# Edge counts carried as an extra row beside the per-node sums, in place of a counting matmul with its own factors

## The chip, the cores and the metric

One core of a Trainium2 chip runs the whole program in one launch. The metric is the device time of the execution in microseconds, lower is better. Matrix products run on TensorE (PE in the profile, its weight loads on PEld), elementwise work on VectorE (DVE), ScalarE (ACT) and GpSimd (POOL). SyncE (SP) issues most DMAs.

## The reference, cut to what matters

```python
h = _leaky(edge_attr @ Wm1.T + bm1)          # 106250 edges, 5 -> 128
h = _leaky(h @ Wm2.T + bm2)
msg = h @ Wm3.T + bm3
aggr = segment_sum(msg, dst, num_segments=6250)
cat = concatenate([x, aggr], axis=-1)        # 6250 nodes, 256 features
nrm = layernorm(cat) * ln_g + ln_b
u = _leaky(nrm @ Wu1.T + bu1)
u = _leaky(u @ Wu2.T + bu2)
return _layernorm(x + u @ Wu3.T + bu3)
```

The edges come sorted by their node `dst`. The kernel sums `h` by node first and multiplies by `Wm3` afterwards, so `bm3` has to be added once for each edge of a node. That is why it needs a count of edges per node.

## The kernel before, in words

**Start.** DMAs bring in the edge attributes, the node numbers and the weights. VectorE works out where each group of edges begins; GpSimd splits the attributes in three bf16 parts, which SyncE stores to DRAM (`parts_dram`) and loads back as `a54`. The weights of the first layer go the same way: VectorE splits them (`wpart`, semaphore `wsplit`), the ScalarE queue stores them (L400) and loads them back as `w54` (L404), and TensorE's first matmul of the loop (L889) needs both `w54` and `a54`. GpSimd zeroes `accT`, the sums by node: 128 features on the partitions, the nodes along the row.

**Edge loop.** 104 turns of 1024 edges, in pieces of eight turns. Each engine runs the same software pipeline: in step s it works on turns s to s-4. In TensorE's step stand, in this order, layer 2 of turn s-2 (L898, sixteen f32 instructions, and L903, eight), layer 1 of turn s (L889, two of 512 columns), the strip sums of turn s-3 (L918: `h2` and a column of ones against a one-hot of the node within a strip of 32 nodes, 16 instructions, result 128 strip nodes x 129), and the node sums of turn s-4 (`node_sums`: L930, and the count L933). Between them ScalarE takes the strip sums out of PSUM as `d_sb` (L426), GpSimd splits them into three bf16 parts `d_part` (L569 to L576), and L930 multiplies the three parts with `oh2`, the one-hot of the strip node within a window of 96 nodes. VectorE adds the 128 x 96 result to `accT` (L723, `add_turn`). The counts take a way of their own: VectorE makes two factors, `ohp` (L709, node number modulo 128) and `cq` (L711, node number over 128, times the count in column 128 of `d_sb`), and L933 multiplies them and accumulates in PSUM bank 7 over all turns. VectorE makes `oh2` (L708) and, for turn s-2, the one-hot of the strips (L700) and the second leaky ReLU (L689) as well.

**Semaphores around the change.** L918 waits for `onehot_ready`, `h2_ready`, `d_ready` and `acc_done`; L930 waits for `d_split` and `pick_ready`; L723 waits for `l2_done` and `d_ready`; L426 waits for `l2_done` and `cnt_done`.

**End of the loop.** VectorE waits for the last add and the last count matmul, copies the counts from PSUM to `cnt` (L742) and releases `edges_done`. TensorE then starts `product_msg(0)` (L978, `accT` times `Wm3`, one tile of nodes), VectorE takes statistics of `x` (L779) and forms the messages, product plus count times `bm3` (L789). The node stage follows: 49 tiles of 128 nodes in 13 steps, a software pipeline again.

## Time and profile before

| | |
|---|---|
| median of 3 runs | 528.73 us (528.43 to 530.5) |
| profiled execution | 527.9 us, its span 526.1 us |
| edge loop | roughly 20 to 370 us of the span |
| node stage | from there to the end |

The span runs from the first to the last instruction of the profiled execution; its own time is a little longer, and the median of the timed runs lies 2.63 us above the span. All positions in microseconds below count from the start of the span.

### The profile page before, as it was taken

How to read it: one execution, taken by the hardware profiler on the slowest of the kernel's cores; microseconds unless marked ns; L12 is line 12 of the kernel's file. 1: busy time of each engine (PE TensorE's matmuls, PEld its weight loads, DVE VectorE, ACT ScalarE, POOL GpSimd, SP SyncE). 2: the span in 40 equal slices, each digit the busy share in tenths (PEclk: the TensorE clock that was granted, in tenths of full speed). 3: DMA queues.
4: the chain of work that ended last, by engine and by line, in shares of the span. 5: the costliest groups of instructions: out<-in, count | busy, mean ns of one | idle time of the engine just before them, and what ended most of it. 6: DMA issues, size and time to landing. Idle time of an engine off the chain costs nothing.

```text
span 526.1 us, 16623 instructions
## 1 busy us (share of the span) xinstructions
PE 482.1 (92%) x5386; PEld 359.9 (68%) x5386; DVE 432.4 (82%) x1123; ACT 342.3 (65%) x636; POOL 312.4 (59%) x612
## 2 busy tenths in 40 slices
PE   0399999999999999999999999997799999999982
PEld 0288888888888888888888888885655555565441
DVE  4579999999999999999999999998657677667652
ACT  0277767676767676767676767674377777777752
POOL 5748585858585858585858585555254454554531
PEclk9999999999999999999999999999599999999997
DMA  3632613131313131313131316210000000100001
GB/s 102 214 73 71 198 36 116 34 116 34 116 34 116 34 116 34 116 34 116 34 116 34 116 34 181 85 33 1 1 6 21 22 20 22 40 22 21 20 21 39
DMA packets 41083, 34.11 MB, mean 65 GB/s; under 512 B 3647, under 2 KB 39291, under 8 KB 41059
## 3 DMA queue, kind: packets, MB, share of 16 engines
q1 hardware_dynamic: 40203, 33.56, 21.1%
q10 hardware_dynamic: 856, 0.27, 0.2%
q8 instruction: 11, 0.18, 0.1%
q14 instruction: 13, 0.11, 0.1%
HBM read 19.11 MB, written 14.71 MB: 64 GB/s over the span
## 4 chain that ended last, share of the span: by engine, by line
PE 73%; DVE 9%; ACT 6%; POOL 5%; issue 3%; DMA 3%; SPq 0%; DVEq 0%; POOLq 0%
PE ps L898 38%; PE ps L918 11%; PE ps L903 7%; PE ps L1011 5%; PE ps L930 5%; PE ps L889 4%; PE ps L999 3%; POOL yrstd L612 3%; ACT o_sb L494 2%; DVE u L686 2%; ACT nrm L472 2%; DVE ybn L822 2%; ACT z L465 2%; DVE bn L779 1%; DVE y L816 1%
## 5 line engine op out<-in xcount | busy, mean ns | idle before, releaser
L898 PE MATMUL ps<-w2t,h 128*128 128x128 f32 x1664 | 212.9, 282 | 0.2
L898 PEld LDWEIGHTS ps<-w2t,h 128*128 128x128 f32 x1664 | 195.4, 193 | 2.5 <-issue 1.2
L416 ACT ACTIVATE relu<-ps 128x512 f32<-128x512 f32 x208 | 112.9, 595 | 104.8 <-PE ps L903 104.8
L689 DVE SCALAR_TENSOR_TENSOR h<-ps,relu 128x512 f32<-128x512 f32 x208 | 134.0, 686 | 25.3 <-ACT relu L416 23.7
L412 ACT ACTIVATE h<-ps 128x1024 f32<-128x1024 f32 x104 | 106.0, 1019 | 2.7 <-PE ps L889 2.7
L569 POOL TENSOR_TENSOR d_part<-d_sb,zero_pc 128x128 bf16<-128x128 f32 x104 | 45.1, 434 | 92.0 <-ACT d_sb L426 88.9
L918 PE MATMUL ps<-h,onehot 128*32 128x129 f32 x1664 | 67.5, 279 | 2.4 <-DVE accT L723 2.3
L700 DVE TENSOR_TENSOR onehot<-iota,dst_rel 128x256 f32<-128x256 f32 x104 | 66.2, 637 | 1.1 <-issue 1.0
L711 DVE TENSOR_SCALAR cq<-iota,node_q,d_sb 128x49 bf16<-128x49 f32 x104 | 59.1, 568 | 0.9 <-ACT d_sb L426 0.9
L918 PEld LDWEIGHTS ps<-h,onehot 128*32 128x32 f32 x1664 | 39.6, 109 | 29.5 <-issue 29.5
L686 DVE SCALAR_TENSOR_TENSOR u<-z 107x512 f32<-107x512 f32 (+3 forms) x52 | 35.3, 696 | 24.3 <-ACT z L465 22.9
L889 PE MATMUL ps<-a,w 54*128 54x512 bf16 x208 | 39.9, 380 | 13.8 <-DMA a<-parts_dram 12.7
L574 POOL TENSOR_TENSOR d_part<-d_rest,zero_pc 128x128 bf16<-128x128 f32 x104 | 47.3, 455 | 8.1
L571 POOL TENSOR_TENSOR d_rest<-d_sb,d_part 128x128 f32<-128x128 f32 x104 | 44.6, 429 | 8.2
L576 POOL TENSOR_TENSOR d_part<-d_rest,d_part 128x128 bf16<-128x128 f32 x104 | 44.6, 429 | 8.2
L999 PE MATMUL ps<-u,wu 107*86 107x512 f32 (+1 forms) x104 | 45.3, 579 | 2.5 <-DVE u L686 2.5
L709 DVE TENSOR_SCALAR ohp<-iota,node_p 128x128 bf16<-128x128 f32 x104 | 46.8, 450 | 0.0
L999 PE MATMUL ps<-nrmT,wu 128*107 128x512 f32 (+1 forms) x104 | 45.2, 580 | 0.3 <-ACT nrmT L456 0.3
L903 PE MATMUL ps<-w,a 54*128 54x128 bf16 x832 | 41.3, 219 | 0.0
L930 PE MATMUL ps<-oh,d_part 128*128 128x96 bf16 x312 | 31.4, 210 | 2.4 <-POOL d_part L576 2.4
L999 PEld LDWEIGHTS ps<-u,wu 107*86 107x86 f32 x104 | 15.1, 160 | 25.3 <-issue 22.8
L609 POOL TENSOR_TENSOR yrstd<-ymv,eps 128x4 f32<-128x4 f32 (+1 forms) x13 | 2.6, 198 | 49.8 <-DVE ymv L827 49.8
(84 smaller groups left out, 607.0 us busy)
## 6 DMA issues: line engine op xcount, KB each, us to landing
parts_dram<-ea_part SPq DMA_DIRECT2D x39, 288.0 KB, 2.7
a<-parts_dram SPq DMA_DIRECT2D x104, 108.0 KB
out<-o_sb SPq DMA_DIRECT2D x11, 256.0 KB, 2.2
ea_sb<-in_ea SPq DMA_DIRECT2D x13, 192.0 KB, 3.2
gdst<-in_dst_g SPq DMA_DIRECT2D x1, 416.0 KB
dst_sb<-in_dst_t SPq DMA_DIRECT2D x1, 416.0 KB, 5.2
wu<-in_wu1t SPq DMA_DIRECT2D x1, 214.0 KB
base_b<-base_dram SPq DMA_DIRECT2D x1, 208.0 KB, 3.0
```

Of the source, the lines that this page charges most:

```text
L412: act.activation(h1[:, j % 2, :, :], ps[:, 0:2, :], ACT.Relu, scale=1.0 - SLOPE).then_inc(h1_ready, 1)
L416: act.activation(relu2[:, j % 2, g, :], ps[:, z2_bank(j, g), :], ACT.Relu, scale=1.0 - SLOPE)\
L574: pool.tensor_tensor(d_part[:, j % 2, 1, :], d_rest[:, j % 2, :], zero_pc[:, 0:D], ALU.add).then_inc(d_step, 1)
L689: return dve.scalar_tensor_tensor(out=out_, in0=z, scalar=SLOPE, in1=relu, op0=ALU.mult, op1=ALU.add)
L700: dve.tensor_tensor(onehot[:, j % 2, :, :], iota[:, 0:SW].unsqueeze(1).to_broadcast([P, TT, SW]), dst_rel[:, bass.ds(i * TT, TT)].unsqueez ...
L711: dve.tensor_scalar(cq[:, j % 2, :], iota[:, 0:NT], node_q[:, bass.ds(i, 1)], d_sb[:, j % 2, D:W], ALU.is_equal, ALU.mult).then_inc(pick_r ...
L889: pe.matmul(ps[:, g, :], w54[part(g), 0, :], a54[part(g), j // 2, e0:e0 + GE], start=True, stop=True).then_inc(s1_done, 1)
L898: pe.matmul(ps[:, z2_bank(j, g), t * P:(t + 1) * P], h1[:, j % 2, g, t * P:(t + 1) * P], w2t[:, :], start=t == 0, stop=False, skip_group_c ...
L903: last = pe.matmul(ps[:, z2_bank(j, g), t * P:(t + 1) * P], a54[part(g), j // 2, e0:e0 + P], w54[part(g), 1, :], start=False, stop=True, s ...
L918: last = pe.matmul(ps[c * SW:(c + 1) * SW, 4, 0:W], onehot[:, j % 2, t, :], h2[:, j % 2, t, 0:W], start=n == 0, stop=n == TT // STRIPS - 1)
L930: last = pe.matmul(ps[:, 4, BY_NODE:BY_NODE + TW], d_part[:, j % 2, p, :], oh2[:, j % 2, :], start=p == 0, stop=p == 2)
L999: last = pe.matmul(ps[0:rows, bank + m, 0:n], w[:, k, m * rows:(m + 1) * rows], act_in[:, k, 0:n], start=k == 0, stop=k == 1)
```

## The change

The column of ones moves from the end of `h2` to its front, so the strip sums have the count in column 0 and the 128 features in columns 1 to 128. GpSimd rounds all 129 columns to bf16 in its first step and goes on with the features alone. TensorE's count matmul and the two factors go. In their place stands a fourth matmul behind the three of the node sums: its weights are columns 0 to 127 of the first part, so the first row of its result is the count by node, and it goes to the 96 PSUM columns beside the sums. One add of VectorE takes both blocks into `acc`, which now has two planes; partition 0 of plane 1 holds the counts. GpSimd zeroes plane 0 as before, ScalarE plane 1. At the loop's end SyncE copies the counts from the one partition to 49 partitions of `cnt_t`, TensorE transposes that into PSUM, and VectorE copies it to `cnt`. `product_msg(0)` stands before the transpose and doesn't wait for the counts. Four conversions of node numbers at the start go with the factors. (Edits of the general branch, which these inputs don't take, are left out.)

```diff
-        d_part = sb("d_part", [P, 2, 3, D], BF16)
-        ohp = sb("ohp", [P, 2, P], BF16)
-        cq = sb("cq", [P, 2, NT], BF16)
-        accT = sb("accT", [P, NB * WIN])
+        d_part = sb("d_part", [P, 2, 3, WH], BF16)
+        acc = sb("acc", [P, 2, NB * WIN])
+        cnt_t = sb("cnt_t", [NT, P])
...
                 load_x(2)
+                sp.wait_ge(acc_done, TURNS)
+                sp.dma_start(cnt_t[:, :], acc[0:1, 1, 0:NT * P]).then_inc(cnt_in, 16)
...
             act.wait_ge(b2row_zero, 1)
             act.dma_start(b2row[DE:R, :], bm2.rearrange("(a p) -> a p", a=1)).then_inc(b2row_in, 16)
+            act.wait_ge(consts, 1)
+            for n in range(NB):
+                act.activation(acc[:, 1, n * WIN:(n + 1) * WIN], iota[:, :], ACT.Copy, scale=0.0).then_inc(acc_zero, 1)
             act.wait_ge(wsplit, 6)
...
                     if has(5):
-                        act.wait_ge(cnt_done, i - 1)
+                        act.wait_ge(d_split, i - 1)
...
-            pool.memset(h2[:, :, :, D:W], 1.0).then_inc(ones_ready, 1)
+            pool.memset(h2[:, :, :, 0:1], 1.0).then_inc(ones_ready, 1)
...
-                    pool.tensor_tensor(d_part[:, j % 2, 0, :], d_sb[:, j % 2, 0:D], zero_pc[:, 0:D], ALU.add).then_inc(d_step, 1)
+                    if not (isinstance(i, int) and i < 2):
+                        pool.wait_ge(l2_done, i - 1)
+                    pool.tensor_tensor(d_part[:, j % 2, 0, 0:W], d_sb[:, j % 2, 0:W], zero_pc[:, 0:W], ALU.add).then_inc(d_step, 1)
...
-            dve.tensor_scalar(node_pi[:, :], node_i[:, :], P - 1, None, ALU.bitwise_and).then_inc(rel_step, 1)
-            dve.tensor_scalar(node_qi[:, :], node_i[:, :], 7, None, ALU.logical_shift_right).then_inc(rel_step, 1)
-            dve.tensor_copy(node_p[:, :], node_pi[:, :]).then_inc(rel_step, 1)
-            dve.tensor_copy(node_q[:, :], node_qi[:, :]).then_inc(rel_step, 1)
...
-                    leaky_sum(h2[:, j % 2, GT * g:GT * (g + 1), 0:D], ps[:, z2_bank(j, g), :].rearrange("p (t f) -> p t f", t=GT),
+                    leaky_sum(h2[:, j % 2, GT * g:GT * (g + 1), 1:W], ps[:, z2_bank(j, g), :].rearrange("p (t f) -> p t f", t=GT),
...
-                        dve.wait_ge(cnt_done, i - 1)
-                    dve.tensor_scalar(oh2[:, j % 2, :], iota[:, 0:TW], rel2[:, bass.ds(i, 1)], None, ALU.is_equal)
-                    dve.tensor_scalar(ohp[:, j % 2, :], iota[:, 0:P], node_p[:, bass.ds(i, 1)], None, ALU.is_equal)
-                    dve.wait_ge(d_ready, i + 1)
-                    dve.tensor_scalar(cq[:, j % 2, :], iota[:, 0:NT], node_q[:, bass.ds(i, 1)], d_sb[:, j % 2, D:W],
-                                      ALU.is_equal, ALU.mult).then_inc(pick_ready, 1)
+                        dve.wait_ge(l2_done, i - 1)
+                    dve.tensor_scalar(oh2[:, j % 2, :], iota[:, 0:TW], rel2[:, bass.ds(i, 1)], None, ALU.is_equal)\
+                        .then_inc(pick_ready, 1)
...
-                    dst = accT[:, bass.ds(at, TW)]
-                    dve.tensor_tensor(dst, ps[:, 4, BY_NODE:BY_NODE + TW], dst, ALU.add).then_inc(acc_done, 1)
+                    dst = acc[:, :, bass.ds(at, TW)]
+                    dve.tensor_tensor(dst, ps[:, 4, BY_NODE:BY_NODE + 2 * TW].rearrange("p (a n) -> p a n", a=2), dst, ALU.add)\
+                        .then_inc(acc_done, 1)
...
-                dve.wait_ge(cnt_done, TURNS)
+                dve.wait_ge(cnt_done, 1)
                 dve.tensor_copy(cnt[:, :], ps[:, 7, 0:NT]).then_inc(edges_done, 1)
...
-                        last = pe.matmul(ps[:, 4, BY_NODE:BY_NODE + TW], d_part[:, j % 2, p, :], oh2[:, j % 2, :],
-                                         start=p == 0, stop=p == 2)
-                    last.then_inc(l2_done, 1)
-                    pe.matmul(ps[:, 7, 0:NT], ohp[:, j % 2, :], cq[:, j % 2, :], start=not has(5), stop=True,
-                              skip_group_check=True).then_inc(cnt_done, 1)
+                        pe.matmul(ps[:, 4, BY_NODE:BY_NODE + TW], d_part[:, j % 2, p, 1:W], oh2[:, j % 2, :],
+                                  start=p == 0, stop=p == 2)
+                    pe.matmul(ps[:, 4, BY_NODE + TW:BY_NODE + 2 * TW], d_part[:, j % 2, 0, 0:D], oh2[:, j % 2, :],
+                              start=True, stop=True).then_inc(l2_done, 1)
...
                 edge_steps(pe, pe_edge_step)
+                pe.wait_ge(acc_done, TURNS)
+                pe.wait_ge(late_in, 16 * N_LATE)
+                product_msg(0)
+                pe.wait_ge(cnt_in, 16)
+                pe.wait_ge(pool_ident, 2)
+                pe.transpose(ps[:, 7, 0:NT], cnt_t[:, :], ident[0:NT, 0:NT]).then_inc(cnt_done, 1)
...
-                if has(2):
+                if has(2) and s > -2:
                     product_msg(s + 2)
```

## Rows read from the trace of the kernel before

**Rows 1.** Chain of work that ended last, share of span by line.

```profile
PE ps L898 38%; PE ps L918 11%; PE ps L903 7%; PE ps L1011 5%; PE ps L930 5%; PE ps L889 4%; PE ps L999 3%; POOL yrstd L612 3%; ACT o_sb L494 2%; DVE u L686 2%; ACT nrm L472 2%; DVE ybn L822 2%; ACT z L465 2%; DVE bn L779 1%; DVE y L816 1%
```

**Rows 2.** Window of 16 turns: us, busy us PE, PEld, DVE, ACT, POOL; clock, DMA.

```profile
173.99:226.40 52.41, 52.40 (x736) 42.80 (x737) 49.22 (x113) 36.39 (x65) 36.68 (x73) 1.00 0.24 75
```

**Rows 3.** Timeline of the first turns: start us, us, instruction, idle before it.

```profile
28.89 0.38 PE L889 MATMUL ps<-a,w 54*128 54x512 bf16 x2
29.19 0.38 PEld L918 LDWEIGHTS ps<-h,onehot 128*32 128x32 f32 x16 [0.26 <-issue]
...
35.05 0.24 DVE L723 TENSOR_TENSOR accT<-ps,accT 128x96 f32 x1
```

**Rows 4.** Timeline, TensorE in one turn from the middle of the loop.

```profile
202.41 0.38 PE L889 MATMUL ps<-a,w 54*128 54x512 bf16 x2
202.71 0.38 PEld L918 LDWEIGHTS ps<-h,onehot 128*32 128x32 f32 x16 [0.27 <-issue]
...
203.29 0.16 PEld L930 LDWEIGHTS ps<-oh,d_part 128*128 128x128 bf16 x3 [0.20 <-issue]
...
203.44 0.19 PE L933 MATMUL ps<-cq,ohp 128*128 128x49 bf16 x1
203.44 0.30 PEld L898 LDWEIGHTS ps<-w2t,h 128*128 128x128 f32 x2
203.46 0.36 PE L898 MATMUL ps<-w2t,h 128*128 128x128 f32 x1
```

**Rows 5.** Instruction groups, VectorE: busy us, mean ns of one, idle before.

```profile
L689 DVE SCALAR_TENSOR_TENSOR h<-ps,relu 128x512 f32<-128x512 f32 x208 | 134.0, 686 | 25.3 <-ACT relu L416 23.7
...
L711 DVE TENSOR_SCALAR cq<-iota,node_q,d_sb 128x49 bf16<-128x49 f32 x104 | 59.1, 568 | 0.9 <-ACT d_sb L426 0.9
...
L709 DVE TENSOR_SCALAR ohp<-iota,node_p 128x128 bf16<-128x128 f32 x104 | 46.8, 450 | 0.0
...
L723 DVE TENSOR_TENSOR accT<-ps,accT 128x96 f32 x104 | 25.4, 244 | 1.9 <-PE ps L930 1.5 <-issue 0.3
...
L816 DVE TENSOR_TENSOR y<-ps,xb 128x512 f32<-128x512 f32 x12 | 8.3, 690 | 18.7 <-PE ps L1011 18.7
```

**Rows 6.** Timeline, from the loop's last turns into the node stage.

```profile
365.13 0.27 DVE L709 TENSOR_SCALAR ohp<-iota,node_p 128x128 bf16<-128x128 f32 x1
...
365.68 0.24 DVE L723 TENSOR_TENSOR accT<-ps,accT 128x96 f32 x1
...
369.94 0.26 DVE L723 TENSOR_TENSOR accT<-ps,accT 128x96 f32 x1 [1.49 <-PE ps L930]
...
370.88 0.29 DVE L779 BATCH_NORM_STATS2 bn<-x_sb 128x6 f32<-128x128 f32 x1 [0.44 <-DVE cnt L742]
371.39 0.35 DVE L789 SCALAR_TENSOR_TENSOR msg<-bm3b,cnt,ps 128x128 f32<-128x128 f32 x1 [0.22 <-PE ps L978]
...
374.83 0.47 PE L989 MATMUL ps<-ident,nrm 128*128 128x128 f32 x1 [0.95 <-ACT nrm L472]
```

**Rows 7.** DMA issues: KB each, median us from issue to landing.

```profile
out<-o_sb SPq DMA_DIRECT2D x11, 256.0 KB, 2.2
...
base_b<-base_dram SPq DMA_DIRECT2D x1, 208.0 KB, 3.0
```

**Rows 8.** Timeline of the start: ScalarE's queue, TensorE's first load in the loop.

```profile
2.94 0.29 ACTq L397 DMA_DIRECT2D b2row<-in_bm  x1
...
12.24 0.29 ACTq L400 DMA_DIRECT2D wparts_dram<-wpart  x1
...
14.96 1.56 ACTq L404 DMA_DIRECT2D w<-wparts_dram  x2
...
17.76 1.28 ACT L412 ACT_TABLE_LOAD   x1 [17.76 <-issue]
...
20.37 0.13 PEld L889 LDWEIGHTS ps<-a,w 54*128 54x128 bf16 x2 [13.19 <-issue]
```

**Rows 9.** Instruction groups, ScalarE.

```profile
L416 ACT ACTIVATE relu<-ps 128x512 f32<-128x512 f32 x208 | 112.9, 595 | 104.8 <-PE ps L903 104.8
```

More of the change, by code:

```diff
@@ L125, in gnn_kernel @@
         d_rest = sb("d_rest", [P, 2, D])
-        d_part = sb("d_part", [P, 2, 3, D], BF16)
-        ohp = sb("ohp", [P, 2, P], BF16)
-        cq = sb("cq", [P, 2, NT], BF16)
-        accT = sb("accT", [P, NB * WIN])
+        d_part = sb("d_part", [P, 2, 3, WH], BF16)
+        acc = sb("acc", [P, 2, NB * WIN])
+        cnt_t = sb("cnt_t", [NT, P])
         cnt = sb("cnt", [P, NT])
-        g_dst = sb("g_dst", [P, 3, TILES], I32)
-        g_dstf = sb("g_dstf", [P, 3, TILES])
-        g_hot = sb("g_hot", [P, 2, WIN])
+        g_dstf = acc[:, 1, 0:3 * TILES].rearrange("p (k t) -> p k t", k=3)
+        g_dst = acc[:, 1, 3 * TILES:5 * TILES].bitcast(I32).rearrange("p (k t) -> p k t", k=2)
+        g_hot = acc[:, 1, 5 * TILES:5 * TILES + WIN]
         g_ohp = sb("g_ohp", [P, P], BF16)
@@ L196, in gnn_kernel @@
         l2_done = sem("l2_done")
+        cnt_in = sem("cnt_in")
         cnt_done = sem("cnt_done")
@@ L558, in _ @@
             for n in range(NB):
-                pool.memset(accT[:, n * WIN:(n + 1) * WIN], 0.0).then_inc(acc_zero, 1)
+                pool.memset(acc[:, 0, n * WIN:(n + 1) * WIN], 0.0).then_inc(acc_zero, 1)
             pool.memset(x_sb[:, NT - 1, :], 0.0).then_inc(x_zero, 1)
@@ L568, in split_strips @@
                     pool.wait_ge(d_ready, i + 1)
-                    pool.tensor_tensor(d_part[:, j % 2, 0, :], d_sb[:, j % 2, 0:D], zero_pc[:, 0:D], ALU.add).then_inc(d_step, 1)
+                    if not (isinstance(i, int) and i < 2):
+                        pool.wait_ge(l2_done, i - 1)
+                    pool.tensor_tensor(d_part[:, j % 2, 0, 0:W], d_sb[:, j % 2, 0:W], zero_pc[:, 0:W], ALU.add).then_inc(d_step, 1)
                     pool.wait_ge(d_step, 3 * i + 1)
-                    pool.tensor_tensor(d_rest[:, j % 2, :], d_sb[:, j % 2, 0:D], d_part[:, j % 2, 0, :], ALU.subtract)\
+                    pool.tensor_tensor(d_rest[:, j % 2, :], d_sb[:, j % 2, 1:W], d_part[:, j % 2, 0, 1:W], ALU.subtract)\
                         .then_inc(d_step, 1)
                     pool.wait_ge(d_step, 3 * i + 2)
-                    pool.tensor_tensor(d_part[:, j % 2, 1, :], d_rest[:, j % 2, :], zero_pc[:, 0:D], ALU.add).then_inc(d_step, 1)
+                    pool.tensor_tensor(d_part[:, j % 2, 1, 1:W], d_rest[:, j % 2, :], zero_pc[:, 0:D], ALU.add).then_inc(d_step, 1)
                     pool.wait_ge(d_step, 3 * i + 3)
-                    pool.tensor_tensor(d_part[:, j % 2, 2, :], d_rest[:, j % 2, :], d_part[:, j % 2, 1, :], ALU.subtract)\
+                    pool.tensor_tensor(d_part[:, j % 2, 2, 1:W], d_rest[:, j % 2, :], d_part[:, j % 2, 1, 1:W], ALU.subtract)\
                         .then_inc(d_split, 1)
@@ L736, in dve_edge_step @@
                         add_turn(s - 4, has)
-                dve.wait_ge(acc_zero, NB)
+                dve.wait_ge(acc_zero, 2 * NB)
                 edge_steps(dve, dve_edge_step)
                 dve.wait_ge(acc_done, TURNS)
-                dve.wait_ge(cnt_done, TURNS)
+                dve.wait_ge(cnt_done, 1)
                 dve.tensor_copy(cnt[:, :], ps[:, 7, 0:NT]).then_inc(edges_done, 1)
             with dve.Else():
-                dve.wait_ge(acc_zero, NB)
+                dve.wait_ge(acc_zero, 2 * NB)
                 dve.tensor_scalar(g_dst[:, 0, :], dst_sb[:, :], P - 1, None, ALU.bitwise_and).then_inc(g_dst_step, 1)
@@ L762, in _ @@
                         n = t * NB + w
-                        dve.tensor_scalar(g_hot[:, 0, :], iota[:, :], float(w * WIN), g_dstf[:, 2, bass.ds(t, 1)],
+                        dve.tensor_scalar(g_hot, iota[:, :], float(w * WIN), g_dstf[:, 2, bass.ds(t, 1)],
                                           ALU.add, ALU.is_equal).then_inc(g_onehot, 1)
                         dve.wait_ge(g_s3_done, n + 1)
-                        dst = accT[:, w * WIN:(w + 1) * WIN]
+                        dst = acc[:, 0, w * WIN:(w + 1) * WIN]
                         dve.tensor_tensor(dst, ps[:, 2, :], dst, ALU.add).then_inc(g_acc_done, 1)
@@ L877, in _, with product_msg @@
             general = pe.value_load(flag[0:1, 0:1], min_val=0, max_val=1)
+            def product_msg(n):
+                nt, t0 = tiles_of(n), from_tile(n)
+                if n >= 1:
+                    pe.wait_ge(msg_ready, n)
+                for t in range(nt):
+                    last = pe.matmul(ps[:, 0, t * P:(t + 1) * P], acc[:, 0, (t0 + t) * P:(t0 + t + 1) * P], w3t[:, :],
+                                     start=True, stop=True)
+                last.then_inc(a2_done, 1)
             with pe.If(general < 1):
@@ L965, in _ @@
                         pe.wait_ge(g_onehot, t * NB + w + 1)
-                        pe.matmul(ps[:, 2, :], h2[:, 0, 0, 0:D], g_hot[:, 0, :], start=True, stop=True)\
+                        pe.matmul(ps[:, 2, :], h2[:, 0, 0, 1:W], g_hot, start=True, stop=True)\
                             .then_inc(g_s3_done, 1)
-            pe.wait_ge(pool_ident, 2)
-            pe.wait_ge(late_in, 16 * N_LATE)
-            pe.wait_ge(edges_done, 1)
-            def product_msg(n):
-                nt, t0 = tiles_of(n), from_tile(n)
-                if n >= 1:
-                    pe.wait_ge(msg_ready, n)
-                for t in range(nt):
-                    last = pe.matmul(ps[:, 0, t * P:(t + 1) * P], accT[:, (t0 + t) * P:(t0 + t + 1) * P], w3t[:, :],
-                                     start=True, stop=True)
-                last.then_inc(a2_done, 1)
+                pe.wait_ge(edges_done, 1)
+                pe.wait_ge(pool_ident, 2)
+                pe.wait_ge(late_in, 16 * N_LATE)
+                product_msg(0)
             def transpose_nrm(s, par):
```

9 lines of the change are left out of this document (2 added, 7 removed).

## The prediction

> **What bounds the kernel now.** I read the chain of waits first: TensorE holds it, with the lines of the edge loop (L898, L918, L903, L930, L889) at nearly two thirds of the span [rows 1]. Then a window of 16 turns from the middle of the loop: in 52.41 us TensorE is busy 52.40 and VectorE 49.22 [rows 2]. Both look full, so the next question is which of the two waits for the other. The instruction groups answer for VectorE: before its second leaky ReLU (L689) it sat idle for 25.3 us in 208 cases, nearly all of it for ScalarE's relu, which comes out of TensorE's layer 2 [rows 5]. So VectorE waits in each turn for work that starts on TensorE.
>
> The timeline answers for TensorE. The only place in a turn where it could wait for VectorE's add is L918 (by `acc_done`). In the middle of the loop L918's first weight load starts 0.30 us after L889 (202.71 against 202.41) [rows 4]. In the first turns the distance is 0.30 us too (29.19 against 28.89), and there no add had run: the first one starts at 35.05 [rows 3]. A gap of the same length with and without the add isn't made by the add. I conclude that the loop goes at TensorE's own pace, 52.41/16 = 3.28 us a turn.
>
> **What the loop loses and gains.** VectorE loses two instructions a turn, 0.45 (`ohp`) and 0.57 us (`cq`). Its add grows from 96 to 192 columns: from 244 ns at 96 to 690 ns for 512 is about 1.07 ns a column, so +0.10 us, 0.34 in all [rows 5]. VectorE is about 0.9 us a turn, 96 us in all, lighter. I price that at 0, since TensorE hides it: the 3.28 us a turn stay. If that reading of the gap is wrong, the price is in the second rival.
>
> TensorE loses the 49-column matmul L933 and gets one of 96 columns with new weights. From the start of L930's loads to L933's start three 96-column steps take 0.15 us, 0.05 each, and L933 is followed by L898 after 0.02 [rows 4]. Counted by columns the new one costs 0.02 to 0.03 us more a turn, 2.1 to 3.1 us in 104 turns. But L898's first weight load starts at 203.44, at the same moment as L933, and the two f32 loads there take 0.30 us together, more than 0.1 us each; L898's first matmul is recorded as 0.36 long because it waits in the array for that load [rows 4]. A preceding matmul of 0.05 us still ends inside the load. So I take 0 and keep 3.1 us as the upper end.
>
> The weights of the three node-sum matmuls now start one bf16 element, 2 bytes, into the row. Three bf16 loads of 128 columns take 0.16 us together, two f32 ones 0.30 [rows 4], so a bf16 load goes about three times as fast, and it hides behind the matmul before it. The trace of before has no load that starts off a 4-byte word. Taking the fast loads as unchanged costs 0; if all three fell back to the f32 pace, they'd cost 3 x 104 x (0.15 - 0.05) = 31 us. I take 0: the nearest rows are the bf16 loads themselves, of the same shape and count. The Trainium skill (TensorE: Matmul & The Clock Gate, Weight-path perf modes) makes the fast load depend on 128 weights, a type other than fp32 and the step between columns, and names no condition on the start. The Trainium skill also says (SBUF — State Buffer, Specifications (TRN2)) that SBUF is read in lines of 16 bytes and that each crossing to a new line pays; no run here shows it, and by that rule alone the shifted loads would touch one line more in each run of columns.
>
> GpSimd's first split step takes 129 columns instead of 128 and gets a wait for `l2_done` two turns back. Behind that wait stand its other three split steps, for which L930 waits, and the next piece's attributes, for which SyncE waits. It costs 0: ScalarE has already waited for the same event before it wrote the `d_sb` that GpSimd needs. GpSimd is busy 36.68 of 52.41 us and ScalarE 36.39, so slightly longer or shifted accesses there hide behind TensorE as well [rows 2].
>
> **The start.** ScalarE now zeroes plane 1, 13 activations of 512 columns, between its DMA issues (free at 2.94 + 0.29 = 3.23) and the store of the split weights at 12.24; its table load of 1.28 us moves there too [rows 8]. The nearest row is 0.595 us for 512 columns [rows 9]: 3.23 + 1.28 + 13 x 0.595 = 12.25, as good as on time. Behind it in the queue stand the store and then the loads of `w54`. Their last issue ends at 14.96 + 1.56 = 16.52; with about 2.7 us to land that is 19.2, and TensorE's first load is at 20.37, held by the attributes [rows 8]. So a slip of 1.1 us is free, and each activation may take 0.68 us before anything moves. From 0 (they go faster in a row) to about 1.7 us late (0.8 us each, hence 13 x 0.205 = 2.7 past the store, less 1.1, rounded up); I take 0. VectorE's four missing conversions give nothing, since TensorE's start hangs on the attributes.
>
> **The end of the loop.** Here I see the cost. Before, the last add ends at 369.94 + 0.26 = 370.20 and the first messages (L789) start at 371.39, 1.19 us later; in between lie the copy of the counts, 0.44 us of waiting and 0.29 of statistics [rows 6]. L789 also had to wait 0.22 us for the product, which now comes earlier.
>
> - The last add ends a bit sooner. In the drain VectorE reached the add at 365.68 and would now reach it at 365.13 in place of `ohp` [rows 6]: 0.55 less the longer add's 0.10 gives 0.45. Off that go another longer add (0.10) and the fourth matmul (about 0.08) in the last turn, and GpSimd's split, which comes next. I take -0.2, between -0.3 and 0.
> - The DMA. SyncE sees the last add, issues, and TensorE waits until 49 x 512 bytes have landed. No row shows a copy inside SBUF. A small store on ScalarE's queue took 14.96 - 12.24 = 2.72 us from its issue to the next issue that waited for it [rows 8]; median landings are 2.2 for the output and 3.0 for a broadcast [rows 7]. I take 2.7, from 2.2 to 3.0.
> - The transpose: 0.47 us for one of 128 x 128 at that place [rows 6]; with 49 columns about 0.4, and 0.05 to wake.
> - Then copy, wait and statistics as before, without the product's 0.22: 0.24 + 0.44 + 0.29 + 0.02 = 0.99.
>
> Sum: -0.2 + 2.7 + 0.45 + 0.99 = 3.94 against 1.19, so +2.75 us. `product_msg(0)` runs under the DMA. Nothing takes up the shift: all later steps (messages, statistics, normalisation, the next product) hang on L789 by data or stand behind it in VectorE's order.
>
> Span 526.1 + 2.75 = 528.85; the median of the runs lies 2.63 us above that span, so 531.5. Half a per cent of 528.73 is 2.64 us, about what a measurement of this kernel can tell from no change (the line is 531.37), and the forecast lies on it.
>
> **Rivals.**
>
> 1. *Short landing* (0.18). The copy stays within the core and writes no DRAM, so it lands in 2.2 us or less, as the output's median [rows 7]. Then the end costs 2.25 or less: 531.0, within half a per cent. Against it: all 25 KB come from one partition. The Trainium skill (DMA: Bandwidth & Descriptors, Anatomy of one DMA) gives a fixed cost of about 2.0 us and calls DRAM the slowest target; by its figure, an estimate, the time would be near 530.8.
> 2. *VectorE did hold TensorE* (0.08). L918's load waits 0.27 us in mid-loop and L930's, which follows on TensorE itself, 0.20 [rows 4]. If the 0.07 beyond are the add's lateness, the lighter VectorE gives 104 x 0.07 = 7.3 us: 524.2, faster. It decides if the gap shrinks by more than 0.05 us a turn; against it stands the same 0.26 before any add [rows 3].
> 3. *The columns count* (0.10). 0.02 to 0.03 a turn: 531.5 + 2.1 to 3.1 = 533.6 to 534.6.
> 4. *Shifted weights load slowly* (0.06). Up to 31 us more, 562; a third of that already gives 542.
> 5. *The start slips* (0.05): up to 1.7 us, 533.2.
>
> **How the numbers follow.** The forecast, an unchanged loop and 2.75 us at the end, gets 0.53: 531.5, from 530.7 to 532.4 by the bounds of landing and drain. It lies on the line, so its chance is split, 0.29 slower and 0.24 within. Slower: 0.29 + 0.10 + 0.06 + 0.05 = 0.50. Within: 0.24 + 0.18 = 0.42. Faster: 0.08. The range from 529.5 to 534.6 takes in rivals 1, 3 and 5, and leaves out 2 and 4, 0.14.
>
> **What will show it.** Right: turns of the loop stay at 3.28 us (16 turns in 52.4), VectorE falls to about 35 of these 52 us with longer waits before L689, L918's gap stays at 0.26 to 0.27. Between the last add and L789 stand some 4.1 us instead of 1.19, most of it the wait for the copy. Wrong: a load of the shifted weights longer than before, a distance from L918 to L898 over 0.75 us, a first loop load of TensorE after 20.4, or a turn that got shorter.

## The result

| | before | after |
|---|---|---|
| median | 529.09 us (528.43 to 530.5, 8 runs) | 531.94 us (531.36 to 532.57, 8 runs) |
| ratio | 1 | 1.0053, interval 1.0042 to 1.0063 |
| span of the profiled execution | 526.1 us | 529.8 us |

The changed kernel takes 2.85 us more, 0.54%: the forecast of 531.5 is 0.44 us off, and the time lies on the line between "within" and "slower" where it was put. To see whether it came about as forecast, I cut both spans at the same events:

| stretch | before | after | difference |
|---|---|---|---|
| start to layer 2 of the third turn | 29.77 | 30.06 | +0.29 |
| from there to layer 2 of the last turn (101 turns) | 330.68 | 331.43 | +0.75 |
| to the end of the last add | 9.74 | 9.73 | 0 |
| to the first message | 1.19 | 3.83 | +2.64 |
| to the end | 154.72 | 154.76 | +0.04 |

The differences add up to 3.7 us, as the spans do, and the medians differ by 2.85: the profiled execution of the kernel before took 527.9 us, 1.2 under the median of its eight runs, that of the changed kernel 531.61, 0.3 under its own. The line that carries less noise is the loop's: three more runs with the same loop (the copy left out, the short copy, the counts in two copies) give 331.45 to 331.53 us. For the kernel before there is one trace.

The first line can't be put down to the change: TensorE's first matmul of the loop hangs on DMAs, and in the profiles of the experiments below it starts anywhere from 20.05 to 21.01 us, the kernel before being at 20.40 and the changed one at 20.88. The kernel before without its factors, whose start is that of the kernel before, is at 20.85.

Busy times and shares of the changed kernel, from its page, to be read with [rows 1, 2, 5]:

```profile
PE 482.8 (91%) x5387; PEld 360.0 (68%) x5387; DVE 345.2 (65%) x911; ACT 349.7 (66%) x649; POOL 319.2 (60%) x612
```

The same 16 turns from the middle, the columns of [rows 2]:

```profile
174.58:227.20 52.62, 52.48 (x737) 42.84 (x737) 36.01 (x81) 36.46 (x64) 37.59 (x73) 1.00 0.24 75
```

VectorE fell from 49.22 to 36.01 us, and the stretch got 0.21 us longer. The groups say where the freed time went, and show something I hadn't looked for. First two lines of the kernel before that weren't shown so far:

```profile
L700 DVE TENSOR_TENSOR onehot<-iota,dst_rel 128x256 f32<-128x256 f32 x104 | 66.2, 637 | 1.1 <-issue 1.0
...
L574 POOL TENSOR_TENSOR d_part<-d_rest,zero_pc 128x128 bf16<-128x128 f32 x104 | 47.3, 455 | 8.1
```

And the changed kernel:

```profile
L690 DVE SCALAR_TENSOR_TENSOR h<-ps,relu 128x512 f32<-128x512 f32 x208 | 134.0, 686 | 94.8 <-ACT relu L420 94.8
...
L580 POOL TENSOR_TENSOR d_part<-d_rest,zero_pc 128x128 bf16<-128x128 f32 x104 | 58.5, 563 | 8.1
...
L701 DVE TENSOR_TENSOR onehot<-iota,dst_rel 128x256 f32<-128x256 f32 x104 | 51.5, 495 | 5.2 <-issue 5.1
...
L721 DVE TENSOR_TENSOR acc<-ps,acc 128x192 f32 x104 | 37.2, 357 | 17.0 <-issue 8.0 <-PE ps L941 2.2 <-ACT d_sb L430 1.6
```

Before L690 VectorE now waits 94.8 us for the relu instead of 25.3 [rows 5]: it waits longer for TensorE, as forecast. The add costs 357 ns, 0.11 more. But GpSimd's third split step (L580), of the same shape as before, went from 455 to 563 ns in the mean, and VectorE's one-hot (L701) from 637 to 495. They overlap in time, and in the rows shown here and below the one that starts first keeps its pace. In a turn inside a piece that is the one-hot:

```profile
87.27 0.41 DVE L701 TENSOR_TENSOR onehot<-iota,dst_rel 128x256 f32<-128x256 f32 x1
...
87.31 0.69 POOL L580 TENSOR_TENSOR d_part<-d_rest,zero_pc 128x128 bf16<-128x128 f32 x1
```

TensorE in one turn inside a piece, beside [rows 4]:

```profile
203.10 0.38 PE L897 MATMUL ps<-a,w 54*128 54x512 bf16 x2
203.41 0.38 PEld L926 LDWEIGHTS ps<-h,onehot 128*32 128x32 f32 x16 [0.27 <-issue]
203.99 0.16 PEld L938 LDWEIGHTS ps<-oh,d_part 128*128 128x128 bf16 x3 [0.20 <-issue]
204.13 0.21 PE L941 MATMUL ps<-oh,d_part 128*128 128x96 bf16 x1
204.13 0.97 PEld L906 LDWEIGHTS ps<-w2t,h 128*128 128x128 f32 x8
204.17 1.01 PE L906 MATMUL ps<-w2t,h 128*128 128x128 f32 x7
```

The three loads of the shifted weights take 0.16 us as before, L926 waits the same 0.27, and from L938's first load to L906 it is 0.18 where it was 0.17. The median turn is 3.256 us against 3.254.

The end of the loop, beside [rows 6]:

```profile
370.44 0.28 PE L941 MATMUL ps<-oh,d_part 128*128 128x96 bf16 x1
370.86 0.36 DVE L721 TENSOR_TENSOR acc<-ps,acc 128x192 f32 x1 [2.18 <-PE ps L941]
371.25 0.92 SPq L355 DMA_DIRECT2D cnt_t<-acc  x1
371.27 0.80 PE L882 MATMUL ps<-w3t,acc 128*128 128x128 f32 x2 [0.55 <-DVE acc L721]
374.07 0.18 PEld L964 LDWEIGHTS ps<-ident,cnt_t 49*128 49x128 f32 x1 [2.30 <-DMA cnt_t<-acc]
374.52 0.21 DVE L741 COPY cnt<-ps 128x49 f32<-128x49 f32 x1 [3.30 <-PE ps L964]
374.84 0.29 DVE L778 BATCH_NORM_STATS2 bn<-x_sb 128x6 f32<-128x128 f32 x1
375.05 0.33 DVE L788 SCALAR_TENSOR_TENSOR msg<-bm3b,cnt,ps 128x128 f32<-128x128 f32 x1
```

The product (L882) runs under the copy, TensorE then waits 2.30 us for the copy, and everything else stands behind in a row. TensorE's granted clock, the share of its full clock that the profile shows as allowed, was 1.00 from 340 to 367 us and 0.50, its lower level of 1.2 GHz, from 369 to 380.7 in both kernels: it had already fallen in the drain, where TensorE waits for GpSimd, and so not because of the copy.

The start, beside [rows 8]:

```profile
3.26 1.28 ACT L401 ACT_TABLE_LOAD   x1 [3.26 <-issue]
4.55 6.87 ACT L401 ACTIVATE acc<-iota 128x512 f32<-128x512 f32 x13
...
12.37 0.29 ACTq L404 DMA_DIRECT2D wparts_dram<-wpart  x1
```

The 13 activations end at 11.42, 0.95 us before the store goes out.

So the end gave nearly what was forecast, and the loop, priced at 0, lost 0.75 us. Where? The last turn of each piece of eight goes over a branch in TensorE's program. From the start of the last small matmul to layer 2's first it is 0.19 to 0.21 us there in the kernel before (0.32 at the first border), and 0.23 to 0.28 in the changed one; over the 11 borders these gaps sum to 2.27 and 2.93 us, 0.66 more. One such border, first of the kernel before (not shown so far):

```profile
223.21 0.28 ACT L426 ACTIVATE d_sb<-ps 128x129 f32<-128x129 f32 x1
...
224.57 0.46 POOL L574 TENSOR_TENSOR d_part<-d_rest,zero_pc 128x128 bf16<-128x128 f32 x1
...
225.10 0.42 POOL L576 TENSOR_TENSOR d_part<-d_rest,d_part 128x128 bf16<-128x128 f32 x1
...
225.49 0.38 PEld L918 LDWEIGHTS ps<-h,onehot 128*32 128x32 f32 x16 [0.26 <-issue]
...
226.21 0.19 PE L933 MATMUL ps<-cq,ohp 128*128 128x49 bf16 x1
226.40 1.86 PEld L898 LDWEIGHTS ps<-w2t,h 128*128 128x128 f32 x16
```

And the same border of the changed one:

```profile
223.96 0.28 ACT L430 ACTIVATE d_sb<-ps 128x129 f32<-128x129 f32 x1
...
225.31 0.46 POOL L580 TENSOR_TENSOR d_part<-d_rest,zero_pc 128x128 bf16<-128x128 f32 x1
225.37 0.68 DVE L701 TENSOR_TENSOR onehot<-iota,dst_rel 128x256 f32<-128x256 f32 x1
...
225.85 0.47 POOL L582 TENSOR_TENSOR d_part<-d_rest,d_part 128x128 bf16<-128x128 f32 x1
...
226.20 0.38 PEld L926 LDWEIGHTS ps<-h,onehot 128*32 128x32 f32 x16 [0.27 <-issue]
...
226.92 0.21 PE L941 MATMUL ps<-oh,d_part 128*128 128x96 bf16 x1
227.19 1.42 PEld L906 LDWEIGHTS ps<-w2t,h 128*128 128x128 f32 x12 [0.21 <-issue]
```

GpSimd's last split step, for which the node sums wait, ended 0.03 us after the strip sums' first load (225.52 against 225.49), and now 0.12 after it (226.32 against 226.20). In both, layer 2 starts 0.87 to 0.88 us after the end of that step. My theory: at a border TensorE goes on that long after the last event it waited for, and the change made GpSimd's step late. Inside a piece the gap stays at 0.03 to 0.04 us, though the step ends up to 0.3 us after the strip sums' first load there.

What made it late at the border isn't the third step, 0.46 us long in both kernels: here GpSimd's step starts first, and the one-hot is the one that takes longer (0.68). Two other things add up to the 0.09 us. ScalarE's copy of the strips (`d_sb`), on which the split hangs, starts 2.24 us ahead of the strip sums' first load instead of 2.28, since it waits for `l2_done`, which the fourth matmul now gives (the run with that matmul in a bank of its own shows it, below). And GpSimd's last step, which starts while the one-hot is still running, takes 0.47 us instead of 0.42.

### The profile page after: what moved, and what is told of

The parts are those of the page before. It is cut to its first block, busy times and chain, and to the rows that moved or that the text cites. A ratio compares the mean times of both kernels' runs of the same rounds, so it can differ in the third digit from the quotient of the medians.

```text
span 529.8 us, 16338 instructions
## 1 busy us (share of the span) xinstructions
PE 482.8 (91%) x5387; PEld 360.0 (68%) x5387; DVE 345.2 (65%) x911; ACT 349.7 (66%) x649; POOL 319.2 (60%) x612
## 4 chain that ended last, share of the span: by engine, by line
PE 73%; DVE 9%; ACT 6%; POOL 5%; DMA 3%; issue 3%; SPq 0%; DVEq 0%; POOLq 0%
PE ps L906 37%; PE ps L926 11%; PE ps L911 6%; PE ps L1017 5%; PE ps L938 5%; PE ps L897 4%; PE ps L1005 3%; POOL yrstd L618 3%; ACT o_sb L498 2%; DVE u L687 2%; ACT nrm L476 2%; DVE ybn L821 2%; ACT z L469 2%; DVE bn L778 2%; DVE y L815 1%
## 5 line engine op out<-in xcount | busy, mean ns | idle before, releaser
L906 PE MATMUL ps<-w2t,h 128*128 128x128 f32 x1664 | 211.4, 281 | 0.7
L906 PEld LDWEIGHTS ps<-w2t,h 128*128 128x128 f32 x1664 | 195.2, 193 | 3.1 <-issue 3.1
L690 DVE SCALAR_TENSOR_TENSOR h<-ps,relu 128x512 f32<-128x512 f32 x208 | 134.0, 686 | 94.8 <-ACT relu L420 94.8
L575 POOL TENSOR_TENSOR d_part<-d_sb,zero_pc 128x129 bf16<-128x129 f32 x104 | 45.7, 439 | 86.0 <-ACT d_sb L430 86.0
L926 PE MATMUL ps<-h,onehot 128*32 128x129 f32 x1664 | 67.6, 279 | 2.0 <-DVE acc L721 2.0
L580 POOL TENSOR_TENSOR d_part<-d_rest,zero_pc 128x128 bf16<-128x128 f32 x104 | 58.5, 563 | 8.1
L926 PEld LDWEIGHTS ps<-h,onehot 128*32 128x32 f32 x1664 | 39.5, 109 | 29.0 <-issue 28.8
L701 DVE TENSOR_TENSOR onehot<-iota,dst_rel 128x256 f32<-128x256 f32 x104 | 51.5, 495 | 5.2 <-issue 5.1
L582 POOL TENSOR_TENSOR d_part<-d_rest,d_part 128x128 bf16<-128x128 f32 x104 | 47.3, 455 | 8.2
L721 DVE TENSOR_TENSOR acc<-ps,acc 128x192 f32 x104 | 37.2, 357 | 17.0 <-issue 8.0
L938 PE MATMUL ps<-oh,d_part 128*128 128x96 bf16 x312 | 31.7, 211 | 2.4 <-POOL d_part L582 2.4
L430 ACT ACTIVATE d_sb<-ps 128x129 f32<-128x129 f32 x104 | 29.1, 280 | 6.7 <-PE ps L926 2.7
L938 PEld LDWEIGHTS ps<-oh,d_part 128*128 128x128 bf16 x312 | 16.5, 99 | 23.3 <-issue 15.0
```

Of the source, the lines that this page charges most:

```text
L580: pool.tensor_tensor(d_part[:, j % 2, 1, 1:W], d_rest[:, j % 2, :], zero_pc[:, 0:D], ALU.add).then_inc(d_step, 1)
L582: pool.tensor_tensor(d_part[:, j % 2, 2, 1:W], d_rest[:, j % 2, :], d_part[:, j % 2, 1, 1:W], ALU.subtract)\
L690: return dve.scalar_tensor_tensor(out=out_, in0=z, scalar=SLOPE, in1=relu, op0=ALU.mult, op1=ALU.add)
L701: dve.tensor_tensor(onehot[:, j % 2, :, :], iota[:, 0:SW].unsqueeze(1).to_broadcast([P, TT, SW]), dst_rel[:, bass.ds(i * TT, TT)].unsqueez ...
L906: pe.matmul(ps[:, z2_bank(j, g), t * P:(t + 1) * P], h1[:, j % 2, g, t * P:(t + 1) * P], w2t[:, :], start=t == 0, stop=False, skip_group_c ...
L926: last = pe.matmul(ps[c * SW:(c + 1) * SW, 4, 0:W], onehot[:, j % 2, t, :], h2[:, j % 2, t, 0:W], start=n == 0, stop=n == TT // STRIPS - 1)
```

## The experiments

Ratios are to the kernel before, run on the same chip. Differences in us are ratios times 528.7. The changed kernel's ratio is 1.0053.

**The copy left out.** SyncE's copy, the transpose and its waits go.

```diff
-                sp.dma_start(cnt_t[:, :], acc[0:1, 1, 0:NT * P]).then_inc(cnt_in, 16)
...
-                pe.transpose(ps[:, 7, 0:NT], cnt_t[:, :], ident[0:NT, 0:NT]).then_inc(cnt_done, 1)
...
-                dve.tensor_copy(cnt[:, :], ps[:, 7, 0:NT]).then_inc(edges_done, 1)
+                dve.memset(cnt[:, :], 0.0).then_inc(edges_done, 1)
```

> The changed kernel without the copy of the counts to 49 partitions and without the transpose; the counts in the message are zeros, so the share of bm3 is missing from the output. Theory (the cost of the change is the wait at the loop's end): in the profile of the changed kernel the copy takes 2.79 us and the transpose with its wake-ups about 0.45 us of the chain, so 3.2 us go: 528.7, that is at or just under the kernel before. Rival (the cost sits in the loop, which got slower by 0.8 us at the borders of the pieces, or in the start): less than 1 us goes, 531 or more.

Measured: 1.0005 (0.9996 to 1.0014), so 2.5 us less than the changed kernel; I had expected 3.2. From the end of the last add to the first message it is 0.89 us, 2.94 less. The rest of the loss is too small for this measurement, but the trace has it: 331.53 us for the 101 turns.

**No fourth matmul.** The add reads the node sums twice instead, so the counts mean nothing.

```diff
+                        last = pe.matmul(ps[:, 4, BY_NODE:BY_NODE + TW], d_part[:, j % 2, p, 1:W], ...
-                    pe.matmul(ps[:, 4, BY_NODE + TW:BY_NODE + 2 * TW], d_part[:, j % 2, 0, 0:D], oh2[:, j % 2, :],
-                              start=True, stop=True).then_inc(l2_done, 1)
+                    last.then_inc(l2_done, 1)
```

> The changed kernel without the fourth matmul of a turn; the add takes the same 192 columns but reads the block of node sums twice, so plane 1 holds no counts and the share of bm3 is wrong in the output. Theory (the fourth matmul hides behind the f32 weight load of layer 2): 0 to 0.2 us less, 531.8, and turns inside a piece stay at 3.25 us. Rival (columns count): 0.02 to 0.04 us a turn, 2 to 4 us less, 528 to 530, and turns of 3.22.

Measured: 0.9992 (0.9983 to 1.0001), 3.2 us less than the changed kernel; turns of 3.214 us, 0.042 shorter. My expectation was wrong. One turn of it:

```profile
205.83 0.30 PE L938 MATMUL ps<-oh,d_part 128*128 128x96 bf16 x3
205.97 2.02 PE L906 MATMUL ps<-w2t,h 128*128 128x128 f32 x16
```

From L938 to L906 it is 0.14 us; with the fourth matmul it is 0.18, and in the kernel before, with L933's 49 columns, 0.17. So a small matmul here isn't free. What is nearly free is to exchange one of 49 columns for one of 96. Either the new one's columns hide under L906's weight load and its being there exposes those of the matmul before it, or its columns count. The next run tells these apart.

**The fourth matmul with 160 columns** (its moving operand is then made of columns of the split parts, so the counts mean nothing).

```diff
-                    pe.matmul(ps[:, 4, BY_NODE + TW:BY_NODE + 2 * TW], d_part[:, j % 2, 0, 0:D], oh2[:, j % 2, :],
+                    pe.matmul(ps[:, 4, BY_NODE + TW:BY_NODE + TW + 160], d_part[:, j % 2, 0, 0:D], d_part[:, j % 2, 1:3, 1:81],
```

> The changed kernel, with the fourth small matmul 160 columns wide in place of 96 (its moving operand are columns of the split parts; the counts mean nothing then). Theory (the fourth's own columns lie under the weight load of the first second-layer matmul behind it, and only its being there shows the third's): 0 to 0.3 us more than the changed kernel, turns of 3.26. Rival (its columns count in full): 64 columns at 0.42 ns, 0.027 us a turn, 2.8 us over 104 turns, 534.5 or more, turns of 3.28.

Measured: 1.0070 (1.0056 to 1.0084), 0.9 us above the changed kernel with overlapping intervals. The trace decides: the median turn is 3.256 us still, and the 101 turns take 331.61 against 331.43, +0.18. The rival wanted 2.8. Columns of the last small matmul hide; its presence costs 0.04 us. Whether that is the columns of the matmul before it, now exposed, or its own weight load, these runs don't tell.

**The kernel before without its factors**: `ohp` and `cq` are made in the first two turns only, the count matmul stays, and the counts mean nothing.

```diff
+                    first = isinstance(i, int) and i < 2
...
+                    if not first:
+                        last.then_inc(pick_ready, 1)
+                        return
```

> The kernel before with VectorE's two factors made in the first two turns alone; the count matmul stays and multiplies those old factors, so the counts in the output are wrong. It takes 1.0 us a turn from VectorE and nothing from TensorE. Theory (TensorE sets the pace): 528.6 to 529.9, no change that can be told, with turns of 3.25 us inside a piece; if the collision of VectorE's one-hot with GpSimd's split is what slowed the borders of the pieces, those gaps grow here too, from 0.19 to about 0.27. Rival (VectorE held TensorE back): 0.07 us a turn or more, 522 or less.

Measured: 1.0029 (1.0016 to 1.0042), slower by 1.5 us. Turns inside a piece stay at 3.25 us, the gap at a border grows from 0.19 to between 0.36 and 0.42, more than the 0.27 I had expected, and the 101 turns take 332.54 us against 330.68. A lighter VectorE alone gains nothing and makes the borders worse. GpSimd's third step is at 588 ns and VectorE's one-hot at 462, as they shifted in the changed kernel. At one border:

```profile
226.43 0.43 DVE L700 TENSOR_TENSOR onehot<-iota,dst_rel 128x256 f32<-128x256 f32 x1
226.49 0.68 POOL L574 TENSOR_TENSOR d_part<-d_rest,zero_pc 128x128 bf16<-128x128 f32 x1
```

The two run side by side, the one-hot starts first, and GpSimd's step takes 0.68 instead of 0.45. So its last step ends 0.26 us after the strip sums' first load.

**The one-hot later**, so that it doesn't run beside GpSimd's split.

```diff
+                        if has(4):
+                            dve.wait_ge(d_split, s - 3)
                         make_onehot(s - 2, (j - 2) % BODY, has)
```

> The changed kernel with one wait more on VectorE: the one-hot of the strips is made only after GpSimd has ended its split of the turn. Theory (the one-hot, with two inputs in SBUF, slows GpSimd's third split step from 0.46 to 0.56 us in the mean, so that its last step ends later and TensorE passes the branch at a piece's border 0.08 us later): the third step falls back to 0.46, the gap at the borders to about 0.19, and the time falls by 0.8 us to 531.1. Rival (the third step is slower since it writes at a 2-byte offset): the step stays at 0.56 and the time at 531.9.

Measured: 1.0104 (1.0089 to 1.0118), 2.7 us slower than the changed kernel. The third step is back at 464 ns, so the one-hot did slow it; but the border gaps stay at 0.28 to 0.30 (0.37 and 0.24 at the first and the last), GpSimd's last step still ends 0.14 us after the strip sums' first load, and one turn more in each piece is 0.1 us longer. My expectation was wrong: the third step's mean had its excess inside the pieces, where it costs nothing, and at the borders it took 0.46 us already. The last step is faster there now (0.41), but the second takes 0.50 instead of 0.43 us. The trace has 1.45 us more in the 101 turns (332.88) and 0.35 more up to the first message. The run confirms the collision and shows that this is no way to mend the borders.

**The first split step on ScalarE**, out of PSUM straight into bf16; GpSimd keeps three.

```diff
-                    act.activation(d_sb[:, j % 2, 0:W], ps[:, 4, 0:W], ACT.Copy).then_inc(d_ready, 1)
+                    act.activation(d_sb[:, j % 2, 0:W], ps[:, 4, 0:W], ACT.Copy)
+                    act.activation(d_part[:, j % 2, 0, 0:W], ps[:, 4, 0:W], ACT.Copy).then_inc(d_ready, 1)
...
-                    pool.tensor_tensor(d_part[:, j % 2, 0, 0:W], d_sb[:, j % 2, 0:W], zero_pc[:, 0:W], ALU.add).then_inc(d_step, 1)
```

> The changed kernel, with the first of GpSimd's four split steps (about 0.45 to 0.5 us) made by ScalarE instead, as a second copy out of PSUM straight into bf16 behind its copy to SBUF. Theory (at the 11 piece borders TensorE goes on about 0.87 us after GpSimd's last step): the last step ends some 0.25 us sooner in its turn; the gap at a border falls from 0.27 to 0.05 or less, and 11 of them give 2 to 2.6 us back, near 529.5. Rival (the borders are set by the branch itself, or by something else that is late): gap still 0.27, time 531.5 to 532.5. Second rival (ScalarE's extra 0.28 us a turn delays its relus): turns longer than 3.26 and the time above 532.

A border of it:

```profile
225.72 0.52 POOL L581 TENSOR_TENSOR d_part<-d_rest,d_part 128x128 bf16<-128x128 f32 x1
...
226.38 0.38 PEld L925 LDWEIGHTS ps<-h,onehot 128*32 128x32 f32 x16 [0.26 <-issue]
...
227.11 0.21 PE L940 MATMUL ps<-oh,d_part 128*128 128x96 bf16 x1
227.29 1.30 PEld L905 LDWEIGHTS ps<-w2t,h 128*128 128x128 f32 x11
```

GpSimd's last step now ends at 226.24, 0.14 us ahead of L925, and the gap is 0.18 (0.19 to 0.24 over the pieces). The 101 turns take 330.79 us, 0.64 less than in the changed kernel and 0.11 more than before. So the late step made the borders long; but 0.19 is a floor of the branch, and the 2 to 2.6 us that I had hoped for aren't there. The kernel before stood at this floor already, so its 0.87 us behind GpSimd's step was no wait for that step. The drain up to the last add is 0.8 us shorter too (8.94). The time, 1.0053 (1.0040 to 1.0067), shows neither; in this profile 0.5 us is lost at the start and 0.8 us behind the first message (155.56 us to the end), where everything runs as before up to the last output instruction and only the last store ends later. Whether the timed runs lost it in the same way isn't to be seen.

**The counts in two copies**: 32 of the 49 tiles after turn 80, under the loop, the rest at its end with a transpose in a later step of the node stage.

```diff
+                sp.wait_ge(acc_done, 80)
+                sp.dma_start(cnt_t[0:32, :], acc[0:1, 1, 0:32 * P]).then_inc(cnt_in, 16)
                 load_x(2)
                 sp.wait_ge(acc_done, TURNS)
-                sp.dma_start(cnt_t[:, :], acc[0:1, 1, 0:NT * P]).then_inc(cnt_in, 16)
+                sp.dma_start(cnt_t[32:NT, :], acc[0:1, 1, 32 * P:NT * P]).then_inc(cnt_late, 16)
```

> The changed kernel, with the row of counts brought over in two parts: nodes 0 to 4095 (32 of 49 tiles) by one copy after turn 80, inside the loop, and the other 17 tiles by a second copy at the loop's end, whose transpose lies in step 0 of the node stage, behind the first messages. It rests on these inputs' order of edges: the turns after the 80th touch no node below 4096. Theory (the loss is the wait for the copy at the loop's end): from the end of the last addition to the first message about 1.0 us again, in place of 3.83; the loop unchanged, 3.25 to 3.26 us a turn; time about 2.7 us under the changed kernel, near 529.2 (ratio to before 0.999 to 1.002). Rival (the copy and transposes cost elsewhere what they save here, as the bank or the queue is in use): 530.5 to 532.

Measured: 1.0003 (0.9993 to 1.0012), 2.6 us less than the changed kernel. Its end:

```profile
371.06 0.36 DVE L725 TENSOR_TENSOR acc<-ps,acc 128x192 f32 x1 [2.17 <-PE ps L948]
371.44 0.70 SPq L359 DMA_DIRECT2D cnt_t<-acc  x1
371.45 0.19 DVE L745 COPY cnt<-ps 128x32 f32<-128x32 f32 x1
...
372.31 0.35 DVE L792 SCALAR_TENSOR_TENSOR msg<-bm3b,cnt,ps 128x128 f32<-128x128 f32 x1 [0.26 <-PE ps L889]
```

0.89 us from the last add to the first message, which waits for the product again. It computes the whole, for edges in this order.

**Both of these together.**

> Both together: counts brought over in two parts as in the early copy, and the first split step made by ScalarE. If both theories hold, the savings add: about 2.7 and 2 to 2.6 us, 526.5 to 527.5, under the kernel before by about 0.4%. If only the copy's holds, near 529.2.

Measured: 0.9985 (0.9976 to 0.9994), 527.78 us beside 528.34: 0.8 us under the kernel before and 3.6 under the changed one, between the two expectations. In the trace the turns take 330.78 us, the way to the first message 0.89, and the drain from the last layer 2 to the last add 8.93 instead of 9.74, since GpSimd has one step less there. Behind the first message it has 155.38 us, 0.6 more than the changed kernel, again in the last store. It leaves nothing out and beats both kernels, the one before by 0.15%.

**The same split in the kernel before** (the diff is that of the first split step).

> The kernel before, with the first of GpSimd's four split steps made by ScalarE. Tells whether that step is worth something by itself or only gives back what the change took. Theory (before, the borders already stand at the branch's own 0.19): gaps 0.19 to 0.2, ratio 0.9985 to 1.0015. Rival (it is a gain of its own): gaps under 0.15, ratio 0.998 or less.

Measured: 1.0063 (1.0049 to 1.0076), slower by 3.3 us, which neither theory had. Borders behind the first stand at 0.19 to 0.24, but three other turns of most pieces take 3.30, 3.44 and 3.35 us. VectorE in one of them:

```profile
180.52 0.24 DVE L722 TENSOR_TENSOR accT<-ps,accT 128x96 f32 x1
180.69 1.11 DVE L699 TENSOR_TENSOR onehot<-iota,dst_rel 128x256 f32<-128x256 f32 x1
181.73 1.28 DVE L688 SCALAR_TENSOR_TENSOR h<-ps,relu 128x512 f32<-128x512 f32 x2
182.93 0.25 DVE L707 TENSOR_SCALAR oh<-iota,rel 128x96 bf16<-128x96 f32 x1
```

No idle time is left: the one-hot takes 1.11 us beside GpSimd's 1.01 us step on the attributes, and with both factors in the turn VectorE sets its length. Here the split on ScalarE pays only with the lighter VectorE that the change brought.

**The copy cut to one row** of 512 bytes; the counts of the other 48 tiles stay zero.

```diff
-                sp.dma_start(cnt_t[:, :], acc[0:1, 1, 0:NT * P]).then_inc(cnt_in, 16)
+                sp.dma_start(cnt_t[0:1, :], acc[0:1, 1, 0:P]).then_inc(cnt_in, 16)
```

> The changed kernel, with the copy at the loop's end cut from 49 rows of 512 bytes to the first row alone (the counts of the other 48 tiles stay zero). Tells whether the 2.8 us are a price of the copy's size or of any copy. Theory (nearly all of it is the same for any copy): issue to landing 2.0 us or more, the first message at most 0.8 us sooner, 531.2 to 532 with before at 528.5 to 529. Rival (25 KB out of one partition set the time): landing under 1.5 us, and the time 1.3 us or more under the changed kernel.

```profile
371.19 0.65 SPq L355 DMA_DIRECT2D cnt_t<-acc  x1
...
372.98 0.18 PEld L965 LDWEIGHTS ps<-ident,cnt_t 49*128 49x128 f32 x1 [1.26 <-DMA cnt_t<-acc]
```

From issue to TensorE's load 1.79 us against 2.82 (371.25 to 374.07) for 49 rows. Both sides were off: 1.8 us are there with 512 bytes already, 1.0 comes with the other 48 rows. Whether these cost by their number or by their bytes, this run doesn't tell. The first message comes 1.03 us sooner (2.80 after the last add). The time, 1.0044 (1.0027 to 1.0061), fits a gain of 1 us and can't confirm it.

**The fourth matmul in a bank of its own**, so that ScalarE's copy of the strips doesn't wait for it, with two adds.

```diff
+                    last.then_inc(l2_done, 1)
-                    pe.matmul(ps[:, 4, BY_NODE + TW:BY_NODE + 2 * TW], ...
+                    pe.matmul(ps[:, 7, BY_NODE:BY_NODE + TW], d_part[:, j % 2, 0, 0:D], oh2[:, j % 2, :],
+                              start=True, stop=True).then_inc(c4_done, 1)
```

> The changed kernel, with the fourth small matmul writing into another PSUM bank with a semaphore of its own, so that ScalarE's copy of the strips no longer waits for it, and the addition made as two, one for each row. Theory (some 0.04 us of the later split steps come from this wait): the gap at a piece border falls from 0.27 to 0.23, 11 borders give 0.4 to 0.5 us back, 531.0 to 531.9 with before at 528.5 to 529. Rival (only the collision on VectorE's and GpSimd's operands makes them late): gap still 0.27 to 0.28, the time the same or, as the second addition collides too, longer.

Measured: 1.0055 (1.0041 to 1.0070), no change in time. The border gap falls to 0.20 to 0.22 in all pieces but the first, and the 101 turns take 330.96 us, 0.47 less; the trace has 0.35 us more up to the first message (4.18) and 0.4 more behind it. At the borders ScalarE's copy is back at 2.28 us ahead of the strip sums' first load, so the wait was worth 0.04 us there. The last split step still takes 0.47 us beside the one-hot, so the collision's part of the lateness stayed. With 0.02 us lost in the second step, the last one ends 0.10 us after that load instead of 0.13. That is less than the 0.07 by which the gap fell: TensorE went on 0.82 to 0.84 us after the step and not 0.87. Both values stand in the changed kernel too (0.83 at two borders, 0.86 to 0.88 at the others); what decides between them is open.

**The borders of all these runs side by side**: the end of GpSimd's last step as seen from the strip sums' first load, and the gap, at the ten borders behind the first.

| run | step ends, us | gap, us |
|---|---|---|
| before, first split step on ScalarE | -0.25 to -0.24 | 0.19 to 0.24 |
| changed, first split step on ScalarE | -0.15 to -0.12 | 0.19 to 0.24 |
| before | +0.03 to +0.04 | 0.19 to 0.21 |
| changed, fourth matmul in its own bank | +0.10 to +0.11 | 0.20 to 0.22 |
| changed | +0.12 to +0.13 | 0.23 to 0.28 |
| changed, one-hot later | +0.13 to +0.14 | 0.24 to 0.30 |
| before, without its factors | +0.26 to +0.27 | 0.36 to 0.42 |

The gap stays near its floor while the step ends no more than 0.1 us after the load, and grows with the lateness beyond.

## Why the prediction was right, point by point

- **TensorE sets the loop, VectorE's load is worth nothing**: right. L918's gap stayed at 0.27 us, VectorE's freed time went into waiting for the relu, and the kernel before without its factors didn't gain. Rival 2 fell.
- **The fourth matmul costs 0**: right for the exchange (0.002 us a turn, 0.2 us), not for the reason as I put it. I had a matmul of 0.05 us end inside L898's load. Its columns do, but its presence costs 0.04 us a turn, 3.5 us in the 101 turns. By its turn of 3.254 us the kernel before paid that for L933 already; no run leaves L933 out. Rival 3 fell with the 160 columns.
- **The shifted weights cost 0**: right, three loads in 0.16 us. Rival 4 fell. The Trainium skill's rule on fast loads (TensorE: Matmul & The Clock Gate, Weight-path perf modes) names no condition on the start, and the trace agrees with it; by the Trainium skill's rule on 16-byte lines (SBUF — State Buffer, Specifications (TRN2)) they would have touched one line more, and the trace shows no price for that.
- **The start costs 0**: right as far as can be told. The activations took 0.53 us each (6.87/13), and the store left at 12.37, 0.13 later than before. TensorE's first loop load came at 20.85 instead of 20.37, which I had named as a sign of being wrong; but the start of the kernel before gave 20.82 in the run without factors, and the changed start 20.02 to 20.98. Rival 5 isn't supported.
- **GpSimd's and ScalarE's edits hide behind TensorE**: this step failed; 0.66 of the loop's 0.75 us stand at the borders. I had gone by the busy shares of a stretch and by an event for which ScalarE had already waited. But the event itself, `l2_done`, moved behind the fourth matmul, and ScalarE's copy with it; and VectorE's one-hot, now earlier, slows GpSimd's last step (0.47 us, and 0.41 in the run with the one-hot later). At the branch between pieces there is no slack for that. Shown: taking a step from GpSimd brings the borders back (0.64 of 0.75 us). Of the step's lateness of 0.09 us at the borders, 0.04 come from ScalarE's later copy, which the fourth matmul in its own bank gave back, and 0.05 are longer split steps beside the one-hot.
- **The drain, -0.2**: it was 0. The node sums of the last turn waited for GpSimd's split, which ended at 370.16, and not for VectorE's add; the run with a split step less on GpSimd had a drain 0.8 us shorter.
- **The DMA, 2.7**: 2.82 from the issue to TensorE's load. Rival 1 (2.2 or less) fell: what spoke against it, 25 KB out of one partition, costs 1.0 us more than 512 bytes. The Trainium skill's fixed cost of about 2.0 us (DMA: Bandwidth & Descriptors, Anatomy of one DMA), which that section fits to DMAs issued by GpSimd, comes near the 1.79 of the short copy, which SyncE issued.
- **Transpose, copy, statistics**: 0.45 from TensorE's load to VectorE's copy, as forecast. From there to the message 0.53 instead of 0.99, because the 0.44 us of waiting ahead of the statistics shrank to 0.11. It is back at 0.45 in the runs with the late one-hot and with the separate bank; why, I can't say.

Sum: +2.64 at the end against +2.95 there in my terms (4.14 less 1.19), 0 in the drain against -0.2, +0.75 in the loop against 0. A term too large and one missing offset each other in part. The forecast is right by its main term, the wait for the copy, which two runs confirm (2.5 and 2.6 us); that +2.75 came within 0.1 us of the measured +2.85 is luck, as these traces sum to 3.7 and the terms were off by 0.2 to 0.75.
